# The engines' order planned anew from corrected durations and another set of urgencies, with one wait added

## The chip, the cores and the metric

One Trainium2 chip, one of its cores. The metric is device microseconds of one execution of the program; the time before is the median of three runs. A profile of one further execution was taken with the hardware profiler.

## What is computed

Two blocks on x of shape 8 x 512 x 128 in float32. Each block has an attention and a mixture of experts, both behind a modulated layer norm (shift, scale and gate come from c and wmod). Cut to what matters:

```python
# block 0, attention: linear attention, 16 heads of 8
q, k = elu(q) + 1, elu(k) + 1
out = (q @ (k^T v)) / (q . sum(k) + 1e-6);  out @ w_proj.T + b_proj
# block 0, experts: layer norm, 8 experts of 128 -> 512 -> 128, two per token
combine, idx = top2(softmax(xn @ Wg.T))
out = sum over the two of combine * (gelu(xn @ W1[e] + b1[e]) @ W2[e] + b2[e])
# block 1, attention: softmax attention, 8 heads, v of 128 per head, heads summed
p = softmax(q k^T / sqrt(16));  out = (p v).reshape(S, B, D, H).sum(-1)
# block 1, experts: 8 experts 128 -> 128, one per token, no gate weight
x + expert_w[argmax(x @ gate_w.T)] @ x
```

## The kernel before

The eight sequences are worked on as four pairs (PAIRS = 4) of 1024 tokens, eight tiles of 128. The work is cut into items, each on one engine and named by a kind, a pair (or batch, or head, or group) and a part: `("DVE", "bn2", 1, 0)` is VectorE's second norm item of block 0's experts for pair 1. The kinds begin with a for block 0's attention, b for its experts, c (and s1, mx, msp, mt, mtc, s2, ex, pv, pvo, fin, fil) for block 1's attention, d and en for its experts.

Those that the text speaks of: an1 (statistics of pair i of x) and an2 (normalising it), anx (adding the projection's bias to x on GpSimd), atr (transposes), aph and apk (elu), akx, anm and aot (linear attention), apr (projection and residual); bn1 and bn2 (norm), bn3 and bn4 (second norm, into z2), btr (transposes of z2), blg (logits), bgt (gates), brk (ranks and slots), bsc (scatter of the tokens to their slots by 16 indirect DMAs from GpSimd), bxl and bxt (a group of slots back in, and its transposes), bw, bh and by (weights, Gelu layer and second layer of one of 23 tiles per pair), byo and bga (store and gather of results); pk (a constant pattern for the scores); cst (stacks of q and k loaded), s1 and mx (scores and their maximum), s2 and ex (scores transposed and Exp); dn1, dn2 and en1 (norm), dtr (transposes), dx (a tile for all eight experts; VectorE masks, GpSimd sums), dy (the same with the sum on VectorE), ds and dst (residual and store). A norm's reciprocal root is taken on GpSimd (L717, L726), between two items of VectorE.

What sets the order is a planner that runs while the program is built. `plan()` lists the items with their durations (LENGTH, in us; where a kind is not in it, the number in `plan()` itself holds), what each waits for, and the PSUM banks that it takes. `arrange()` is a list scheduler: at each step every engine offers, of the items that can start within 0.1 us (NEAR) of its earliest one, the one of highest rank; the item that starts first is put in the order. The rank is the longest path to the end, in planned us, plus the kind's URGENCY. Items of one kind on one engine keep their order. Each engine then carries out its own list in that order; nothing of the planned times is in the program but this order, the choice of banks, and the fillers: in the opening (up to the first bh), where the plan sees TensorE idle for more than 0.7 us ahead of an item, it gets matmuls on an identity (L1315), 0.23 us of plan each:

```python
opening = ORDER["PE"][:ORDER["PE"].index(("bh", 0, 0)) + 1]
...
if it in opening and IDLE["PE", kind, i, j] > .7:
    keep_busy(min(IDLE["PE", kind, i, j] - .4, 12.0))
```

The waits are semaphores written out by hand in each engine's function. In VectorE's, apr ends with an addition that raises a_x, and bn1 waits for a_x before it reads x.

Of the kernel before, what the change touches and what calls it, by code (L numbers as in the profile page):

```python
# [8 lines left out]
ACT = mybir.ActivationFunctionType  # L9
# [40 lines left out]
def halves(i):  # L50
# [1 line left out]


LENGTH = {
    ('PE', 'pc'): 1.84, ('DVE', 'pc'): 0.44, ('PE', 'pm'): 2.0, ('ACT', 'pm'): 1.01, ('DVE', 'pvw'): 2.25,
    ('POOL', 'pk'): 8.3, ('DVE', 'an1'): 2.4, ('POOL', 'an1'): 1.78, ('DVE', 'an2'): 2.12, ('POOL', 'anx'): 2.91,
    ('PE', 'atr'): 1.5, ('ACT', 'atr'): 1.93, ('PE', 'aq'): 2.2, ('ACT', 'aq'): 2.59, ('DVE', 'aph'): 1.25,
    ('PE', 'akv'): 1.73, ('ACT', 'akv'): 1.58, ('DVE', 'apk'): 0.65, ('PE', 'akx'): 2.2, ('DVE', 'akx'): 0.75,
    ('PE', 'anm'): 1.09, ('DVE', 'anm'): 1.73, ('PE', 'aot'): 1.1, ('ACT', 'aot'): 1.02, ('PE', 'apr'): 2.1,
    ('DVE', 'apr'): 2.49, ('DVE', 'bn1'): 2.48, ('POOL', 'bn1'): 1.84, ('DVE', 'bn2'): 4.9, ('DVE', 'bn3'): 2.49,  # L60
    ('POOL', 'bn3'): 1.83, ('DVE', 'bn4'): 2.07, ('PE', 'btr'): 1.13, ('ACT', 'btr'): 1.34, ('PE', 'blg'): 2.33,
    ('DVE', 'blm'): 0.48, ('ACT', 'blg'): 0.26, ('DVE', 'blg'): 4.42, ('PE', 'brk'): 1.95, ('DVE', 'brk'): 4.15,
    ('POOL', 'bsc'): 4.8, ('DVE', 'bgt'): 0.57, ('PE', 'bgt'): 0.16, ('ACT', 'bgt'): 0.21, ('PE', 'bgb'): 1.94,
    ('DVE', 'bgb'): 1.22, ('PE', 'bxt'): 0.44, ('ACT', 'bxt'): 0.78, ('SP', 'bw'): 2.1, ('PE', 'bh'): 0.93,
    ('ACT', 'bh'): 1.14, ('PE', 'by'): 0.93, ('ACT', 'by'): 0.48, ('POOL', 'bga'): 4.73, ('DVE', 'bcm'): 1.05,
    ('DVE', 'bcb'): 2.44, ('DVE', 'cn1'): 1.64, ('POOL', 'cn1'): 3.43, ('DVE', 'cn2'): 2.6, ('POOL', 'cn2'): 4.8,
    ('DVE', 'cn3'): 1.55, ('POOL', 'cn3'): 3.38, ('DVE', 'cn4'): 3.0, ('PE', 'ctr'): 0.95, ('ACT', 'ctr'): 1.44,
    ('PE', 'cpq'): 1.74, ('ACT', 'cpq'): 1.48, ('DVE', 'cpq'): 1.32, ('POOL', 'cpt'): 3.24, ('PE', 'cpv'): 0.99,
    ('DVE', 'cpv'): 0.65, ('PE', 's1'): 0.45, ('DVE', 'mx'): 1.13, ('DVE', 'msp'): 0.8, ('PE', 'mt'): 0.32,
    ('PE', 's2'): 0.23, ('ACT', 'ex'): 0.49, ('PE', 'pv'): 1.03, ('ACT', 'pvo'): 0.58, ('PE', 'fin'): 1.0,  # L70
    ('DVE', 'fin'): 1.28, ('POOL', 'fin'): 4.82, ('DVE', 'dw'): 1.33, ('DVE', 'dn1'): 1.55, ('POOL', 'dn1'): 3.41,
    ('DVE', 'dn2'): 3.0, ('PE', 'dtr'): 1.06, ('ACT', 'dtr'): 1.87, ('PE', 'dlg'): 2.72, ('DVE', 'dlg'): 1.26,
    ('PE', 'dx'): 1.79, ('DVE', 'dx'): 1.22, ('POOL', 'dx'): 2.6, ('DVE', 'dy'): 2.2, ('PE', 'fil'): 0.98,
    ('DVE', 'fil'): 3.22, ('DVE', 'en1'): 2.48, ('POOL', 'en1'): 1.65,
}
LATENCY = {
    ('SP', 'bxl', 'PE', 'bxt'): 4.5, ('SP', 'cst', 'PE', 's1'): 8.5,
}
HOP = 0.1
URGENCY = {  # L80
    'an2': -80, 'anx': 40, 'aot': 10, 'apk': 10, 'bcb': -40, 'bcm': -160, 'bga': -40, 'bgt': 20, 'blm': -20,
# [3 lines left out]
}  # L85
NEAR = 0.1

# [277 lines left out]
def build(nc, io, out):  # L365
    ctx = ExitStack()
    with ctx:
# [106 lines left out]
        sq, pm = ab.take(E, E), ab.take(NT, E)  # L474
        tl, st8, en = ab.take(E), ab.take(E), ab.take(E)
        ex = ab.base[:, at:at + TILES * (E - 1)].rearrange("p (t e) -> p t e", t=TILES)
# [78 lines left out]
        def tiles(buf, pair):  # L555
            return buf[:, pair * NT:pair * NT + NT, :]
# [6 lines left out]
        def psum(kind, i=0, j=0):  # L563
            cls, n, _ = USE[kind, i, j]
            return bank(2 * n, 2) if cls == "pair" else bank(4 + n)
# [368 lines left out]
        def _(v):  # L934
# [53 lines left out]
            def normalise(kind, i, src, dst, done):  # L988
                n = NORMS.index(kind)
                v.wait_ge(rstd_ready[kind], i + 1)  # L990
                if kind in OWN_NORMS:
                    own.wait()
                for t in range(NT):
                    last = nc.vector.tensor_scalar(dst[:, t, :], src[:, t, :], mom[:, n, t, 0:1],  # L994
                                                   rstd[:, n, t:t + 1], ALU.subtract, ALU.mult)
                if done is None:
                    own.link(last)
                else:
                    last.then_inc(done, 1)
# [10 lines left out]
            for kind, i, j in ORDER["DVE"]:  # L1010
                it = kind, i, j
                if it in USE and kind != "bgt":
                    ps = psum(*it)
# [21 lines left out]
                if kind == "an2":  # L1035
                    if i:
                        v.wait_ge(a_oT, i)
                    normalise("an1", i, tiles(X, i), za, a_z)
                if kind == "aph":
                    emptied(v, "aq", i)  # L1040
# [58 lines left out]
                if kind == "blm":  # L1099
                    ps = psum("blg", i)  # L1100
# [463 lines left out]
```

## Time and profile before

| | us |
|---|---|
| median of 3 runs (712.08 to 717.42) | 714.04 |
| profiled execution | 715.12 |
| its span, first to last instruction | 713.4 |
| TensorE busy (matmuls) | 632.6 (89%) |
| VectorE busy | 517.7 (73%) |
| ScalarE busy | 376.3 (53%) |
| GpSimd busy | 330.9 (46%) |
| TensorE's mean granted clock | 0.964 of full speed |

The profile names the engines PE (TensorE; PEld is its weight load), DVE (VectorE), ACT (ScalarE), POOL (GpSimd) and SP (the queue that issues most transfers). Times in a timeline count from the span's first instruction. In brackets stands how long an engine was idle ahead of a row and what ended that. Matmuls are pipelined and their ends are modelled, so neighbouring rows can overlap by some tenths of a microsecond.

### The profile page before, as it was taken

Reading aid. Unit: us, or ns where it says so; the run is one execution under the profiler, and the core shown is the slowest. Engines: PE = TensorE matmul, PEld = TensorE weight load, DVE = VectorE, ACT = ScalarE, POOL = GpSimd, SP = SyncE. Lnnn points to the kernel's source line nnn. Section 1 sums busy time; section 2 is a strip of 40 time slices with the busy share of each in tenths; the row PEclk is TensorE's granted clock in tenths of the full one; section 3 lists DMA queues with packets and bytes.
Section 4 is the critical chain, followed back from the end, with each engine's and each line's share of the span. In section 5 each row is a group of like instructions: output and inputs, shape, how many; then the busy total and the mean of one; then the engine's idle time right before and its main releaser. Section 6 shows DMA issues by size and latency. Waiting matters only on the chain. (4 is left out here: it accounts for less than half of the span.)

```text
span 713.4 us, 11766 instructions
## 1 busy us (share of the span) xinstructions
PE 632.6 (89%) x3791; PEld 391.5 (55%) x3791; DVE 517.7 (73%) x1283; ACT 376.3 (53%) x848; POOL 330.9 (46%) x374
## 2 busy tenths in 40 slices
PE   8987887999799889998888997999899999997784
PEld 4655557997799789876643721332322333444241
DVE  6586947455477956345697588999798897588877
ACT  3332047568846566664388775676477569141010
POOL 5112386075568577787004355452231010869434
PEclk9999999999999999999899999999899999999899
DMA  8200435688777889999941525261425500010111
GB/s 334 92 1 1 142 107 174 175 280 286 246 228 253 258 265 301 319 284 316 273 164 60 110 87 114 75 121 43 60 68 111 83 7 1 0 30 0 30 30 29
DMA packets 40316, 99.18 MB, mean 139 GB/s; under 512 B 6352, under 2 KB 17424, under 8 KB 38720
## 3 DMA queue, kind: packets, MB, share of 16 engines
q1 hardware_dynamic: 35728, 89.71, 43.2%
q0 software_dynamic: 4096, 8.40, 3.7%
q8 instruction: 31, 0.51, 0.3%
q14 instruction: 29, 0.24, 0.1%
q10 hardware_dynamic: 432, 0.34, 0.1%
HBM read 76.20 MB, written 22.02 MB: 138 GB/s over the span
## 5 line engine op out<-in xcount | busy, mean ns | idle before, releaser
L913 ACT ACTIVATE bufa<-PS 128x512 f32<-128x512 f32 x256 | 135.0, 604 | 74.0 <-PE PS L1484 41.6
L1211 DVE TENSOR_REDUCE mxs<-PS 128x2 f32<-128x1024 f32 x128 | 151.1, 1220 | 29.7 <-PE PS L1469 29.1
L872 ACT ACTIVATE bufb<-PS,bufb 128x128 f32<-128x128 f32 x368 | 103.2, 377 | 66.3 <-PE PS L1435 66.1
L1435 PE MATMUL PS<-bufb 128*128 128x128 f32 x736 | 100.5, 284 | 12.4 <-DMA bufb<-in_experts_dram 10.7
L1443 PE MATMUL PS<-bufb 128*128 128x128 f32 x736 | 100.4, 282 | 6.0 <-ACT bufb L872 5.9
L1435 PEld LDWEIGHTS PS<-bufb 128*128 128x128 f32 x736 | 92.4, 197 | 19.4 <-issue 13.8
L1443 PEld LDWEIGHTS PS<-bufb 128*128 128x128 f32 x736 | 92.2, 196 | 11.7 <-ACT bufb L872 8.3
L751 POOL DMA_INDIRECT slots_in<-bufb x64 | 66.1, 1033 | 63.9 <-DVE bufb L1157 45.3
L1484 PE MATMUL PS<-stk 108*128 108x512 bf16 x256 | 84.4, 388 | 7.3 <-ACT bufa L913 4.2
L1469 PE MATMUL PS<-stk 96*128 96x512 bf16 x256 | 77.7, 392 | 5.9 <-DVE mxs L1211 4.9
L762 POOL DMA_INDIRECT bufb<-slots_out,bufb x64 | 62.3, 973 | 34.8 <-issue 30.0
L1519 PE MATMUL PS<-bufb 128*128 128x512 f32 x128 | 67.1, 673 | 10.1 <-DVE bufb L1278 5.2
L1494 PE MATMUL PS<-bufa,vv 128*32 128x512 f32 x512 | 68.5, 611 | 0.5 <-ACT bufa L913 0.5
L1484 PEld LDWEIGHTS PS<-stk 108*128 108x128 bf16 x256 | 23.8, 98 | 72.1 <-ACT bufa L913 48.9
L719 POOL TENSOR_TENSOR mom<-st 128x16 f32<-128x16 f32 x11 | 2.7, 244 | 105.6 <-DVE st L970 105.6
L1519 PEld LDWEIGHTS PS<-bufb 128*128 128x128 f32 x128 | 25.8, 212 | 46.4 <-issue 22.5
L717 POOL TENSOR_TENSOR rstd<-rstd,mhalf 128x8 f32<-128x8 f32 x13 | 23.5, 1811 | 52.7 <-DVE rstd L986 52.5
L1469 PEld LDWEIGHTS PS<-stk 96*128 96x128 bf16 x256 | 20.6, 99 | 47.4 <-DVE mxs L1211 23.1
L786 POOL TENSOR_TENSOR bufb<-bufb 128x512 f32<-128x512 f32 x24 | 31.3, 1302 | 30.6 <-DVE bufb L1278 30.6
L1315 PE MATMUL PS<-identb 128*128 128x512 bf16 x167 | 41.6, 396 | 2.2 <-POOL dm L679 2.2
L1278 DVE TENSOR_TENSOR bufb<-PS,bufb 128x1024 f32<-128x1024 f32 x24 | 29.2, 1221 | 13.4 <-PE PS L1519 10.1
L864 ACT ACTIVATE bufb<-PS,cols 128x512 f32<-128x512 f32 (+1 forms) x24 | 18.3, 770 | 20.5 <-PE PS L1428 20.3
(251 smaller groups left out, 956.7 us busy)
## 6 DMA issues: line engine op xcount, KB each, us to landing
bufb<-in_experts_dram SPq DMA_DIRECT2D x92, 514.0 KB, 4.8
stk<-split SPq DMA_DIRECT2D x56, 128.0 KB, 7.3
slots_out<-bufb SPq DMA_DIRECT2D x24, 256.0 KB, 5.5
split<-terms SPq DMA_DIRECT2D x8, 768.0 KB, 4.5
bufb<-slots_in SPq DMA_DIRECT2D x20, 256.0 KB, 3.4
slots_in<-hb SPq DMA_DIRECT2D x2, 1536.0 KB, 9.3
stk<-split SPq DMA_DIRECT2D x8, 384.0 KB, 4.6
X<-in_x_dram SPq DMA_DIRECT2D x4, 512.0 KB, 6.9
```

Source lines behind the costliest of these rows:

```text
L751: nc.gpsimd.indirect_dma_start(xs[i % 2], bass.IndirectOffsetOnAxis(ap=posi[i][:, k, t:t + 1], axis=0), z2[:, t, :], None).then_inc(sc_out ...
L762: nc.gpsimd.indirect_dma_start(yt[:, k, t, :], None, yd[i % 2], bass.IndirectOffsetOnAxis(ap=posi[i][:, k, t:t + 1], axis=0)).then_inc(ga_ ...
L872: last = nc.scalar.activation(hs[:, n % HR, fc, :], ps[:, P * fc:P * fc + P], ACT.Gelu_apprx_tanh, bias=ws[:, n % WR, F + fc:F + fc + 1])
L913: nc.scalar.activation(probs[:, i % PR, j, :], psum("s2", i, j), ACT.Exp, scale=DH1 ** -0.5)\
L1211: nc.vector.tensor_reduce(mxs[:, gr % 2, 2 * j:2 * j + 2, h], psum("s1", i, j).rearrange("p (c n) -> p c n", c=2), axis=AX.X, op=ALU.max)\
L1315: nc.tensor.matmul(bank(7), identb[:, :], identb[:, :].unsqueeze(1).broadcast_to([P, 4, P]), start=True, stop=True)
L1435: last = nc.tensor.matmul(ps[:, P * fc:P * fc + P], ws[:, n % WR, P * fc:P * fc + P], xq[:, q % 2, P * x:P * x + P], start=True, stop=True)
L1443: last = nc.tensor.matmul(y, hs[:, n % HR, fc, :], ws[:, n % WR, W2AT + D * fc:W2AT + D * fc + D], start=(fc == 0), stop=(fc == FC - 1))
L1469: last = nc.tensor.matmul(ps[:, S * (c % 2):S * (c % 2) + S], qst[b % 2][0:KS, h, P * c:P * c + P], kst[b % 2][0:KS, h, :], start=True, st ...
L1484: nc.tensor.matmul(ps, kst[b % 2][0:KM, h, P * c:P * c + P], qst[b % 2][0:KM, h, :], start=True, stop=True).then_inc(c_s2x, 1)
L1494: last = nc.tensor.matmul(bank(7)[32 * hh:32 * hh + 32, :], vv[:, b % 3, j, 4 * (i % 2) + hh, :], probs[:, n % PR, hh, :], start=(j == 0), ...
L1519: last = nc.tensor.matmul(ps[:, 512 * e2:512 * e2 + 512], xTd[i % 2][:, P * j:P * j + P], expT[:, 4 * e2:4 * e2 + 4, :].rearrange("p e d - ...
```

## The change

Of the 98 durations in the planner's list 70 stay. Three entries go (PE aq, DVE bn2, DVE en1), so that the number in `plan()` holds for them (1.8, 4.7, 2.6), ACT mt is added, and 24 get another value, most of them on TensorE. The 38 urgencies become a set of 31; a kind that is in neither has 0. One wait is added for an2. Of LENGTH the diff below shows the entries that change, one to an entry, without eight that change by 0.01 or 0.02 and with aq, bn2 and en1 as removed:

```diff
 LENGTH = {
-    ('PE', 'pm'): 2.0,   ('PE', 'atr'): 1.5,  ('PE', 'aq'): 2.2,   ('PE', 'akx'): 2.2,
-    ('PE', 'anm'): 1.09, ('PE', 'aot'): 1.1,  ('PE', 'apr'): 2.1,  ('PE', 'btr'): 1.13,
-    ('PE', 'blg'): 2.33, ('PE', 'dtr'): 1.06, ('PE', 'dlg'): 2.72, ('DVE', 'bn4'): 2.07,
-    ('DVE', 'bn2'): 4.9, ('DVE', 'cn2'): 2.6, ('DVE', 'cn4'): 3.0, ('DVE', 'dn2'): 3.0,
-    ('DVE', 'dy'): 2.2,  ('DVE', 'en1'): 2.48, ('POOL', 'en1'): 1.65,
+    ('PE', 'pm'): 1.8,   ('PE', 'atr'): 0.95, ('PE', 'akx'): 1.85, ('PE', 'anm'): 1.0,
+    ('PE', 'aot'): 0.95, ('PE', 'apr'): 1.9,  ('PE', 'btr'): 0.95, ('PE', 'blg'): 1.75,
+    ('PE', 'dtr'): 0.9,  ('PE', 'dlg'): 1.8,  ('DVE', 'bn4'): 2.4, ('DVE', 'cn2'): 2.3,
+    ('DVE', 'cn4'): 2.6, ('DVE', 'dn2'): 2.8, ('DVE', 'dy'): 2.55, ('ACT', 'mt'): 0.55,
+    ('POOL', 'en1'): 1.9,
...
 URGENCY = {
-    'an2': -80, 'anx': 40, 'aot': 10, 'apk': 10, 'bcb': -40, 'bcm': -160, 'bga': -40, 'bgt': 20, 'blm': -20,
-    'bn1': -10, 'bn3': 20, 'bn4': -80, 'btr': -10, 'bw': -10, 'bxl': 20, 'byo': 10, 'ckp': 20, 'cn2': -10, 'cn3': -40,
-    'cn4': -80, 'cpt': -20, 'cpv': 10, 'cst': 80, 'cto': 20, 'dl': 40, 'dlg': -10, 'dn1': -20, 'dn2': -40, 'ds': -10,
-    'dst': -40, 'dtr': -40, 'dw': -80, 'ex': 40, 'fin': 20, 'mt': 40, 'mtc': 10, 'pk': 160, 'pm': -10,
+    'an2': 20, 'anm': 10, 'anx': 40, 'aph': 160, 'atr': -40, 'bcb': -40, 'bcm': 20, 'bn3': -40, 'btr': 160, 'bxl': 20,
+    'byo': 40, 'ckp': 40, 'cn2': 40, 'cn4': -80, 'cpt': -10, 'cst': 40, 'ctr': -10, 'dn1': -80, 'dn2': 160, 'dy': -160,
+    'en1': 10, 'ex': -10, 'fil': -10, 'fin': 10, 'msp': 10, 'mtc': 160, 'mx': 160, 'ps': 20, 'pv': -10, 'pvo': -10,
+    'pvw': -160,
 }
...
                 if kind == "an2":
                     if i:
                         v.wait_ge(a_oT, i)
+                        v.wait_ge(a_x, i)
                     normalise("an1", i, tiles(X, i), za, a_z)
```

## Rows read from the trace of the kernel before

**Rows 1.** The page's head: the span.
```profile
span 713.4 us, 11766 instructions
```

**Rows 2.** Stages: busy (x count) of PE, PEld, DVE, ACT, POOL; clock, DMA share, GB/s.
```profile
0.00:109.40 109.40, 92.91 (x482) 60.11 (x483) 75.22 (x268) 31.66 (x57) 44.66 (x60) 0.98 0.32 113
109.40:200.00 90.60, 81.32 (x660) 77.31 (x657) 50.13 (x170) 67.50 (x174) 44.52 (x39) 0.98 0.74 234
200.00:320.00 120.00, 112.46 (x890) 103.49 (x889) 75.95 (x245) 72.07 (x211) 85.70 (x97) 0.99 0.87 275
320.00:440.00 120.00, 103.56 (x629) 60.02 (x627) 86.74 (x151) 77.81 (x169) 48.90 (x53) 0.96 0.57 162
440.00:600.00 160.00, 152.13 (x830) 49.56 (x831) 142.60 (x261) 107.51 (x201) 40.74 (x46) 0.97 0.35 69
600.00:713.40 113.40, 90.26 (x311) 40.97 (x308) 87.02 (x189) 19.70 (x40) 66.33 (x81) 0.91 0.08 19
```

**Rows 3.** Groups by line: busy us, mean ns | idle ahead, its releaser. The fillers.
```profile
L1315 PE MATMUL PS<-identb 128*128 128x512 bf16 x167 | 41.6, 396 | 2.2 <-POOL dm L679 2.2
```

**Rows 4.** Groups by line and shape: the addition at the end of apr.
```profile
L1079 DVE TENSOR_TENSOR X<-X,bufa 128x1024 f32<-128x1024 f32 x4 | 4.9, 1225 | 0.1
```

**Rows 5.** Timeline of VectorE: start, duration, line; an1(2), bn2(0), bn4(0), bn2(1).
```profile
44.97 1.64 DVE L979 BATCH_NORM_STATS2 st<-X 128x6 f32<-128x128 f32 x8
...
47.37 2.14 DVE L994 TENSOR_SCALAR stk<-X,mom,rstd 128x128 f32<-128x128 f32 x8
...
56.68 4.42 DVE L994 TENSOR_SCALAR bufb<-stk,mom,rstd 128x128 f32<-128x128 f32 x8 [0.92 <-POOL rstd L717]
...
111.96 2.14 DVE L994 TENSOR_SCALAR hb<-X,mom,rstd 128x128 f32<-128x128 f32 x8 [3.07 <-issue]
```

**Rows 6.** Timeline of TensorE: btr(0), blg(0), the ranking brk(0), btr(1).
```profile
61.25 1.80 PE L1392 MATMUL PS<-identf,bufb 128*128 128x128 f32 x8 [4.00 <-DVE bufb L994]
...
65.59 1.85 PE L1398 MATMUL PS<-cols,vv 128*128 128x8 f32 x16
...
74.37 0.44 PE L1405 MATMUL PS<-bufb 128*128 128x72 f32 x2 [0.56 <-DVE bufa L1068]
...
125.47 1.20 PE L1392 MATMUL PS<-identf,bufb 128*128 128x128 f32 x8 [2.55 <-DVE bufb L994]
```

**Rows 7.** Timeline of GpSimd: anx(1), the pattern pk, two reciprocal roots.
```profile
57.14 2.34 POOL L739 TENSOR_TENSOR X<-X,bufa 128x1024 f32<-128x1024 f32 x1
...
102.27 1.79 POOL L728 MEMSET rest<- 12x2048 bf16 x1
...
110.20 3.30 POOL L717 TENSOR_TENSOR rstd<-rstd,mhalf 128x8 f32<-128x8 f32 x2
```

**Rows 8.** Waits of TensorE: total us, times, longest.
```profile
PE PS L1435 <- DMA bufb<-in_experts_dram: 10.7, 8, 3.2
```

**Rows 9.** The tail: dn2(3), dtr(3); VectorE's waits from 660 us on.
```profile
664.30 3.90 DVE L994 TENSOR_SCALAR bufb<-X,mom,rstd 128x128 f32<-128x128 f32 x8
...
681.16 1.04 PE L1506 MATMUL PS<-identf,bufb 128*128 128x128 f32 x8
...
DVE bufb L1287 <- PE PS L1519: 3.7, 6, 1.1
DVE bufb L1278 <- PE PS L1519: 2.2, 1, 2.2
```

**Rows 10.** ScalarE from 363 us: stage, groups of table loads, the first load.
```profile
363.00:411.00 48.00, 42.68 (x277) 23.93 (x275) 35.37 (x74) 39.62 (x78) 14.03 (x20) 1.00 0.38 95
...
L913 ACT ACT_TABLE_LOAD x4 | 5.1, 1283 | 0.1
L872 ACT ACT_TABLE_LOAD x3 | 3.8, 1283 | 0.1
...
363.17 1.28 ACT L913 ACT_TABLE_LOAD   x1
364.47 1.08 ACT L913 ACTIVATE bufa<-PS 128x512 f32<-128x512 f32 x2
```

More of the change, by code:

```diff
@@ L54 @@
 LENGTH = {
-    ('PE', 'pc'): 1.84, ('DVE', 'pc'): 0.44, ('PE', 'pm'): 2.0, ('ACT', 'pm'): 1.01, ('DVE', 'pvw'): 2.25,
+    ('PE', 'pc'): 1.84, ('DVE', 'pc'): 0.44, ('PE', 'pm'): 1.8, ('ACT', 'pm'): 1.01, ('DVE', 'pvw'): 2.25,
     ('POOL', 'pk'): 8.3, ('DVE', 'an1'): 2.4, ('POOL', 'an1'): 1.78, ('DVE', 'an2'): 2.12, ('POOL', 'anx'): 2.91,
-    ('PE', 'atr'): 1.5, ('ACT', 'atr'): 1.93, ('PE', 'aq'): 2.2, ('ACT', 'aq'): 2.59, ('DVE', 'aph'): 1.25,
-    ('PE', 'akv'): 1.73, ('ACT', 'akv'): 1.58, ('DVE', 'apk'): 0.65, ('PE', 'akx'): 2.2, ('DVE', 'akx'): 0.75,
@@ L59 @@
[L59 to L73, printed above, removed]
@@ L74 @@
-    ('DVE', 'fil'): 3.22, ('DVE', 'en1'): 2.48, ('POOL', 'en1'): 1.65,
+    ('PE', 'atr'): 0.95, ('ACT', 'atr'): 1.93, ('ACT', 'aq'): 2.59, ('DVE', 'aph'): 1.25, ('PE', 'akv'): 1.73,
+    ('ACT', 'akv'): 1.58, ('DVE', 'apk'): 0.65, ('PE', 'akx'): 1.85, ('DVE', 'akx'): 0.75, ('PE', 'anm'): 1.0,
+    ('DVE', 'anm'): 1.73, ('PE', 'aot'): 0.95, ('ACT', 'aot'): 1.02, ('PE', 'apr'): 1.9, ('DVE', 'apr'): 2.49,
+    ('DVE', 'bn1'): 2.48, ('POOL', 'bn1'): 1.84, ('DVE', 'bn3'): 2.49, ('POOL', 'bn3'): 1.83, ('DVE', 'bn4'): 2.4,
@@ new lines @@
+    ('PE', 'btr'): 0.95, ('ACT', 'btr'): 1.34, ('PE', 'blg'): 1.75, ('DVE', 'blm'): 0.48, ('ACT', 'blg'): 0.26,
+    ('DVE', 'blg'): 4.42, ('PE', 'brk'): 1.95, ('DVE', 'brk'): 4.15, ('POOL', 'bsc'): 4.8, ('DVE', 'bgt'): 0.57,
+    ('PE', 'bgt'): 0.16, ('ACT', 'bgt'): 0.21, ('PE', 'bgb'): 1.93, ('DVE', 'bgb'): 1.22, ('PE', 'bxt'): 0.44,
+    ('ACT', 'bxt'): 0.78, ('SP', 'bw'): 2.1, ('PE', 'bh'): 0.92, ('ACT', 'bh'): 1.14, ('PE', 'by'): 0.92,
+    ('ACT', 'by'): 0.48, ('POOL', 'bga'): 4.73, ('DVE', 'bcm'): 1.05, ('DVE', 'bcb'): 2.44, ('DVE', 'cn1'): 1.64,
@@ new lines @@
+    ('POOL', 'cn1'): 3.43, ('DVE', 'cn2'): 2.3, ('POOL', 'cn2'): 4.8, ('DVE', 'cn3'): 1.55, ('POOL', 'cn3'): 3.38,
+    ('DVE', 'cn4'): 2.6, ('PE', 'ctr'): 0.95, ('ACT', 'ctr'): 1.44, ('PE', 'cpq'): 1.74, ('ACT', 'cpq'): 1.48,
+    ('DVE', 'cpq'): 1.32, ('POOL', 'cpt'): 3.24, ('PE', 'cpv'): 0.99, ('DVE', 'cpv'): 0.65, ('PE', 's1'): 0.45,
+    ('DVE', 'mx'): 1.13, ('DVE', 'msp'): 0.8, ('PE', 'mt'): 0.32, ('ACT', 'mt'): 0.55, ('PE', 's2'): 0.22,
+    ('ACT', 'ex'): 0.5, ('PE', 'pv'): 1.02, ('ACT', 'pvo'): 0.58, ('PE', 'fin'): 1.0, ('DVE', 'fin'): 1.28,
@@ L75 @@
+    ('POOL', 'fin'): 4.82, ('DVE', 'dw'): 1.33, ('DVE', 'dn1'): 1.55, ('POOL', 'dn1'): 3.41, ('DVE', 'dn2'): 2.8,
+    ('PE', 'dtr'): 0.9, ('ACT', 'dtr'): 1.87, ('PE', 'dlg'): 1.8, ('DVE', 'dlg'): 1.26, ('PE', 'dx'): 1.77,
+    ('DVE', 'dx'): 1.22, ('POOL', 'dx'): 2.6, ('DVE', 'dy'): 2.55, ('PE', 'fil'): 0.98, ('DVE', 'fil'): 3.2,
+    ('POOL', 'en1'): 1.9,
 }
```

## The prediction

> **What bounds the kernel now.** I read the span first, then the busy time of each engine by stages, then the timelines of the stages in which TensorE has gaps, and last the lists of waits. The profiled execution took 715.12 us, its span is 713.4 us [rows 1], so 1.7 us lie around the span; the median of the three runs is 714.04 us, 1.1 us less. My sum is made against 715.12 us and then moved by those 1.1 us.
>
> In the table by stages [rows 2] the reader should see that TensorE is the engine to count. Its busy times add up to 92.91 + 81.32 + 112.46 + 103.56 + 152.13 + 90.26 = 632.64 us, and 41.6 us of that is filler [rows 3], matmuls that compute nothing. So 591.0 us is work that any order must do, and 713.4 - 591.0 = 122.4 us is not work: 16.5 us of gaps and the fillers (all of which stand before 109.4 us) in the opening, 9.3 us of gaps up to 200 us, 7.5 + 16.4 + 7.9 = 31.8 us up to 600 us, and 23.1 us in the last 113.4 us. A new order can win only there, or in the clock, whose mean is 0.91 in the last stage and 0.96 to 0.99 elsewhere [rows 2].
>
> **The change, part by part.** It edits three things: durations and urgencies that the planner reads, and one wait. Every engine's instructions stay the same in kind and number (the count of fillers apart); what moves is who stands ahead of whom, on all five queues. I did not have the new order, so I work from which items change places by their urgency, and bound what each can bring.
>
> *The wait.* The normalising pass an2 of VectorE, pair 1 on, now waits for a_x, a semaphore that VectorE itself raises at the end of apr. It is needed only where an2 stands directly behind apr, so the new order does that somewhere; before, bn1 stood between and waited for the same. Queued behind it is the rest of VectorE's order, and TensorE's transposes (atr) after that. The row of L1079 is a wait of the same kind, VectorE for its own last result: 0.1 us in four times [rows 4]. Three times 0.03 us is nothing.
>
> *The opening chain, from bn1(0) to the slots of pair 0.* bn2(0) starts at 47.37 us because the statistics an1(2) (from 44.97) were put in while bn1's reciprocal root was out on GpSimd; that is 2.4 us. bn4(0) takes 4.42 us where the same eight instructions take 2.14 in bn2 [rows 5]. Its transposes then find TensorE after 4.00 us of idle time and take 1.80 us, and the ranking matmul waits behind the anm pass of pair 1, whose two halves stand ahead of the ranking on VectorE as well (1.73 us each in the planner's list) [rows 6]. an2 rises from -80 to +20 and aph from 0 to +160, so the attention items of pair 1 come earlier and should be out of the way by the time of the ranking. Gain: at most 2.4 + 3.5 = 5.9 us, at least none, since the planner never leaves VectorE idle for an item that is about to be ready. I take half, -3 us. Some of the planner's durations are now nearer to the rows (the logits blg were 2.33, are 1.75, the row says 1.85 [rows 6]), some are not: bn4 went from 2.07 to 2.4, and the row says 4.42; its transposes btr went from 1.13 to 0.95, and the row says 1.80. For TensorE's short items on this chain the correction moves its idle time hardly at all, as its next item moves with them; I cost the change in the number of fillers at nothing, hidden in the gaps where TensorE waits for VectorE or ScalarE. If that cover goes, each filler is 0.25 us (41.6 / 167) [rows 3].
>
> *The pattern pk on GpSimd.* Its urgency falls from +160 to 0. Before, it stands directly behind the scatters of pair 0, runs from 102.27 to 110.2 us, and the reciprocal roots of bn1(1) and an1(3) come behind it, at 110.20 [rows 7]; bn2(1) starts at 111.96 [rows 5]. Nothing needs the pattern until the attention of the second layer. So bn2(1) can start 110.20 - 102.27 = 7.9 us earlier. This is the one move whose sign I hold to be sure. What it is worth is less: TensorE works on pair 0's experts meanwhile. Of the 9.3 us of gaps before 200 us, 2.55 us is the wait for bn4(1) at 125.47 [rows 6], and the table's 81.32 us of work in 90.6 us says that the rest is spread thin. Bounds: 0 and -7.9 us; I take -3 us, just over the one gap that it feeds directly.
>
> *The middle, 200 to 600 us.* cst falls from 80 to 40, byo and ckp rise, ex falls from +40 to -10, mx rises to +160. On SP's queue a store or stack load with a wait, put ahead of expert weights, holds the weights up; TensorE waited 10.7 us for them in eight times [rows 8]. On TensorE the work is 368 us of 400. I see no direction. Bounds: a quarter of the gaps back, -8 us, or the wait for weights doubled, +10.7 us. I take -1 us, for the better durations.
>
> *The tail.* The transposes of pair 3 (dtr) start on TensorE at 681.16 us, 13 us after its normalising pass dn2 (664.30 and 3.90 us long) is done, behind tiles of pair 2 [rows 9]. dn2 rises from -40 to +160, dy falls to -160, and dy's duration is corrected from 2.2 to 2.55. VectorE sets the end here; in the last stretch it waited for TensorE for 3.7 + 2.2 = 5.9 us [rows 9]. Bounds: -5.9 us, or two more passes as long as 4.42, +4.6 us. I take -2 us.
>
> Sum: -3 - 3 - 1 - 2 = -9 us; 715.12 - 9 = 706.1 us for a profiled execution, **705.0 us** for the median.
>
> **A rule beside it.** While bn4(0) ran, GpSimd's addition anx ran from 57.14 for 2.34 us [rows 7], and bn4 was 4.42 - 2.14 = 2.28 us too long. The Trainium skill (SBUF — State Buffer, section SBUF: two separate sides) says that VectorE in its two-port mode and GpSimd share one port pair as an exclusive lock, held for the whole instruction by whoever starts first. The trace agrees: the stretch is one GpSimd instruction, not a share of it. The planner knows nothing of it, and anx is still tied to the end of bn3's root, so it still meets bn4.
>
> **The rivals.**
> (a) *Collisions eat the gain.* VectorE has 24 normalising passes of eight instructions. If the new order puts four more of them on the path beside GpSimd's additions, 4 x 2.28 = 9.1 us come back: 714 us. For it: dn2's urgency puts it among GpSimd's sums in the tail. Against it: from 320 to 600 us GpSimd is busy only 48.90 + 40.74 = 89.6 us of 280 [rows 2].
> (b) *TensorE takes it all.* The gaps close in the opening and open again at the weights or at the clock, since 591 us of work stay: about 714 us. For it: in the weights' stage DMA is at 0.87 [rows 2]. Against it: that stage still has 7.5 us of gaps only partly due to weights.
> (c) *The other side: ScalarE swaps tables.* From 363 to 411 us it alternates between Gelu for the last experts and Exp for the first scores, and is busy 39.62 us of 48, with a load of 1.28 us at each change, seven of them in this stretch [rows 10]. ex has lost its urgency against bh. The slack is 48 - 39.62 = 8.4 us, so from 8.4 / 1.30 = 6 more loads on, ScalarE is the bound; 13 more cancel my 9 us. With 20 more the stage costs 20 x 1.30 - 8.4 = +17.6 us: 705.0 + 17.6 = 723 us. Against it: if pair 3's experts come earlier, fewer alternate with scores. The Trainium skill (ScalarE: Activation LUTs, section What ACT_TABLE_LOAD costs) puts a switch at about 2.66 us with its drain; the trace shows the next activation 1.30 us after the load began [rows 10], so the row is used. By the page's figure those 20 would give an estimated 750 us.
>
> **How the numbers follow.** The forecast gets 0.55 (own range 697 to 712), (a) 0.12, (b) 0.18, (c) 0.15. One per cent is about what a measurement of this kernel can tell from no change, so the bounds are 706.9 and 721.2 us. Seven in ten of the forecast's share lie below 706.9: 0.39. With (a), (b), the rest of the forecast and a quarter of (c) the middle is 0.50; slower 0.11. The range goes from 697, all four steps near their better bounds by half, to 721, where (c) begins to weigh.
>
> **What would show it.** Right: no memset or select of pk ahead of the second reciprocal root after the scatters; bn2(1) before 106 us; the first expert matmul before 109.4 us; the gaps of TensorE up to 200 us below 24 us without fillers; dtr of pair 3 before 681 us counted from the end of fil. Wrong: more than seven table loads where Gelu and Exp meet, more waits for expert weights than 10.7 us, or the pass bn4 or dn2 stretched more often than before. The weakest term is the middle: it holds the largest gaps and I know no sign for it.

## The result, and the profile after

The changed kernel takes 723.14 us (median of 12 executions, 717.23 to 728.88), the kernel before 714.34 us beside it; the ratio is 1.0102, 95% interval 1.0073 to 1.0132. It is about 1% slower, where 705 us was forecast. The profiled execution took 724.93 us, its span is 723.2 us against 713.4 [rows 1]. Executions of one kernel lie apart by 1% either way, and the longer ones have the lower mean clock (the kernel before: 708 us at 0.976, 717 at 0.955); so a profile says where time can go, and the ratios say how much.

The table by stages of the changed kernel, to be held against [rows 2] (same columns, the last stage 9.6 us longer):

```profile
0.00:109.40 109.40, 96.65 (x504) 61.26 (x505) 76.83 (x265) 33.21 (x59) 45.77 (x61) 0.98 0.32 115
109.40:200.00 90.60, 79.59 (x644) 75.89 (x643) 54.17 (x189) 61.97 (x165) 43.72 (x38) 0.94 0.71 228
200.00:320.00 120.00, 107.70 (x861) 99.51 (x861) 77.84 (x232) 73.42 (x212) 85.38 (x96) 0.99 0.84 267
320.00:440.00 120.00, 107.61 (x662) 62.33 (x664) 86.64 (x152) 75.00 (x169) 47.70 (x53) 0.96 0.58 169
440.00:600.00 160.00, 144.74 (x752) 51.44 (x748) 138.19 (x258) 94.29 (x178) 54.80 (x66) 0.94 0.36 72
600.00:723.00 123.00, 100.94 (x395) 42.85 (x386) 93.48 (x192) 35.31 (x67) 54.59 (x64) 0.90 0.07 18
```

The stages up to 440 us are even in sum. From 440 to 600 us TensorE is busy 144.74 us where it was 152.13, at a clock of 0.94 where it was 0.97, and ScalarE, which works on the scores there, 94.29 where it was 107.51: the softmax has fallen behind. The groups that answer to [rows 3], [rows 8] and [rows 10]:

```profile
L1316 PE MATMUL PS<-identb 128*128 128x512 bf16 x175 | 44.5, 402 | 2.2 <-POOL dm L679 2.2
```

```profile
PE PS L1393 <- DVE bufb L994: 11.6, 2, 8.3
PE PS L1436 <- DMA bufb<-in_experts_dram: 11.1, 6, 4.2
```

```profile
L913 ACT ACT_TABLE_LOAD x2 | 2.6, 1283 | 0.0
L872 ACT ACT_TABLE_LOAD x2 | 2.6, 1283 | 0.0
```

There are eight more fillers, about as much waiting for expert weights as before (11.1 us against 10.7), and four table loads from 363 to 411 us instead of seven. The wait of 8.3 us for bn4, in the first line of the second view, belongs to the first place below.

**Two places in the timelines.** The first is the pattern pk. VectorE and then GpSimd of the changed kernel, bn2(1) and pk (the first row of each view, then what stands beside it):

```profile
103.33 5.40 DVE L994 TENSOR_SCALAR hb<-X,mom,rstd 128x128 f32<-128x128 f32 x8 [3.68 <-issue]
108.76 1.23 DVE L1092 TENSOR_TENSOR hb<-hb,modb 128x1024 f32<-128x1024 f32 x1
110.02 2.81 DVE L1093 TENSOR_TENSOR hb<-hb,modb 128x1024 f32<-128x1024 f32 x1
```

```profile
101.55 3.31 POOL L717 TENSOR_TENSOR rstd<-rstd,mhalf 128x8 f32<-128x8 f32 x2
104.79 1.79 POOL L728 MEMSET rest<- 12x2048 bf16 x1
106.73 5.02 POOL L730 TENSOR_SCALAR_AFFINE_SELECT rest<-rest 12x2048 bf16<-12x2048 bf16 x2
111.90 2.71 POOL L732 TENSOR_SCALAR_AFFINE_SELECT rest<-rest 12x2048 bf16<-12x2048 bf16 x1
```

The roots now stand ahead of pk, and bn2(1) starts at 103.33 us instead of 111.96 [rows 5]. But its eight instructions take 5.40 us instead of 2.14 and its last product 2.81 instead of 1.23, beside pk. bn3(1) starts at 116.15 us, before at 116.66: 8.6 us of lead are 0.5 us one item later. On TensorE the new order has put btr(1) three expert products earlier (behind by(0,3) instead of bh(0,6)), while bn4(1), which it waits for, is done no earlier. So btr(1) starts half a microsecond before its old time, and TensorE idles 8.28 us ahead of it instead of 2.55 [rows 6]:

```profile
124.95 1.94 PE L1393 MATMUL PS<-identf,bufb 128*128 128x128 f32 x8 [8.28 <-DVE bufb L994]
```

The second is where the softmax loses time: cn2(3) on VectorE, cpt(4) on GpSimd, and TensorE.

```profile
450.51 4.73 DVE L994 TENSOR_SCALAR Hb<-X,mom,rstd 128x128 f32<-128x128 f32 x8 [0.38 <-POOL rstd L726]
455.16 1.22 DVE L1212 TENSOR_REDUCE mxs<-PS 128x2 f32<-128x1024 f32 x1
```

```profile
450.38 1.03 POOL L774 CAST terms<-rest 128x1024 bf16<-128x1024 f32 x1
451.48 2.14 POOL L775 TENSOR_TENSOR terms<-rest,terms 128x1024 bf16<-128x1024 f32 x1
```

```profile
456.44 0.90 PE L1470 MATMUL PS<-stk 96*128 96x512 bf16 x2 [2.75 <-DVE mxs L1212]
...
476.04 0.60 PE L1470 MATMUL PS<-stk 96*128 96x512 bf16 x2 [1.32 <-DVE mxs L1212]
477.36 2.17 PE L1470 MATMUL PS<-stk 96*128 96x512 bf16 x4 [0.71 <-DVE rest L1198]
479.71 0.59 PE L1476 MATMUL PS<-identb,mxt 128*12 128x128 bf16 x4 [0.18 <-DVE mxs L1212]
480.97 1.03 PE L1470 MATMUL PS<-stk 96*128 96x512 bf16 x2 [0.67 <-ACT stk L906]
```

cn2(3) was put ahead of the maxima mx(24) that TensorE's score banks wait for, and is stretched to 4.73 us beside cpt(4). Then mt(6), which releases the next score products s2, stands behind scores that wait for VectorE one by one: its maxima were ready at 471.1 us, it starts at 479.71, and the pair of matmuls that takes 0.60 us takes 1.03.

Last, seven more of the expert items of pairs 0 to 2 (24 against 17: five tiles dx, one dtr, one dlg) stand ahead of the last softmax product. With the lost time that moves the end of the softmax: fil(3,0) starts at 665.46 us instead of 645.53. Behind it there are 57.74 us to the end of the span instead of 67.87. So + 19.93 - 10.13 = + 9.80 us, the whole difference of the spans. Of the 19.9 us the seven items are 5 x 1.88 + 1.04 + 1.9 = 12.3 by their rows at full clock, and 7.6 us is lost.

### The profile page after: what moved, and what is told of

It reads as the page before. It is cut to its first block and busy times, and to the rows that moved or that the text cites. A ratio compares the mean times of both kernels' runs of the same rounds, so it can differ in the third digit from the quotient of the medians.

```text
span 723.2 us, 11781 instructions
## 1 busy us (share of the span) xinstructions
PE 637.2 (88%) x3799; PEld 393.3 (54%) x3799; DVE 527.2 (73%) x1283; ACT 373.2 (52%) x846; POOL 332.0 (46%) x374
## 5 line engine op out<-in xcount | busy, mean ns | idle before, releaser
L872 ACT ACTIVATE bufb<-PS,bufb 128x128 f32<-128x128 f32 x368 | 103.3, 375 | 78.7 <-PE PS L1436 78.5
L1436 PE MATMUL PS<-bufb 128*128 128x128 f32 x736 | 101.0, 284 | 12.5 <-DMA bufb<-in_experts_dram 11.1
L1436 PEld LDWEIGHTS PS<-bufb 128*128 128x128 f32 x736 | 92.3, 197 | 22.5 <-issue 18.3
L1444 PEld LDWEIGHTS PS<-bufb 128*128 128x128 f32 x736 | 91.0, 195 | 11.4 <-ACT bufb L872 9.4
L1520 PE MATMUL PS<-bufb 128*128 128x512 f32 x128 | 65.3, 645 | 7.4 <-DVE bufb L1279 4.1
L1485 PEld LDWEIGHTS PS<-stk 108*128 108x128 bf16 x256 | 23.8, 100 | 70.1 <-ACT bufa L913 44.6
L1316 PE MATMUL PS<-identb 128*128 128x512 bf16 x175 | 44.5, 402 | 2.2 <-POOL dm L679 2.2
L1520 PEld LDWEIGHTS PS<-bufb 128*128 128x128 f32 x128 | 24.6, 201 | 38.0 <-issue 21.6
L717 POOL TENSOR_TENSOR rstd<-rstd,mhalf 128x8 f32<-128x8 f32 x13 | 22.0, 1692 | 49.5 <-DVE rstd L986 49.4
L1316 PEld LDWEIGHTS PS<-identb 128*128 128x128 bf16 x175 | 17.9, 103 | 22.6 <-issue 5.5
```

The source lines that it names most:

```text
L872: last = nc.scalar.activation(hs[:, n % HR, fc, :], ps[:, P * fc:P * fc + P], ACT.Gelu_apprx_tanh, bias=ws[:, n % WR, F + fc:F + fc + 1])
L1316: nc.tensor.matmul(bank(7), identb[:, :], identb[:, :].unsqueeze(1).broadcast_to([P, 4, P]), start=True, stop=True)
L1436: last = nc.tensor.matmul(ps[:, P * fc:P * fc + P], ws[:, n % WR, P * fc:P * fc + P], xq[:, q % 2, P * x:P * x + P], start=True, stop=True)
L1444: last = nc.tensor.matmul(y, hs[:, n % HR, fc, :], ws[:, n % WR, W2AT + D * fc:W2AT + D * fc + D], start=(fc == 0), stop=(fc == FC - 1))
L1485: nc.tensor.matmul(ps, kst[b % 2][0:KM, h, P * c:P * c + P], qst[b % 2][0:KM, h, :], start=True, stop=True).then_inc(c_s2x, 1)
L1520: last = nc.tensor.matmul(ps[:, 512 * e2:512 * e2 + 512], xTd[i % 2][:, P * j:P * j + P], expT[:, 4 * e2:4 * e2 + 4, :].rearrange("p e d - ...
```

## The experiments

The planner was given the old durations and urgencies beside the new ones, and a list of stretches: the order of one plan up to the planned start of an item, then that of the other. The wait on a_x and every engine's instructions but the fillers stay; the order differs. The opening has 175 fillers where the changed kernel's order stands and 167 where the old one does, but 162 in middle_new, stall_short and pk_free, whose idle times were planned with the old durations. All ratios are to the kernel before.

**1. Which part of the order.**

```diff
-        ORDER, USE, IDLE = arrange(*plan())
+        ORDER, USE, IDLE = spliced("new", "old", ('PE', 'fin', 0, 0))   # head_new_tail_old
+        ORDER, USE, IDLE = spliced("old", "new", ('PE', 'fin', 0, 0))   # head_old_tail_new
```

> The planner's new order up to the point where it starts fin of pair 0 (about 446 us), the old order for everything behind it; the wait on a_x stays. Theory T (what is lost is lost behind 446 us: expert tiles of pairs 0 and 1 go into the softmax of pair 3, whose end moves 20 us back, and the chain fil, en1, dn2(3), dtr, dlg, dx, ds of pair 3 stands bare at the end): 713 to 717 us, as before. Rival S (the loss was made in the opening and the weights' stage, pk beside bn2(1) and the work that went behind it, and only comes out at the end): 720 us or more.

> The other way round: the old order up to fin of pair 0, the new one behind it. Theory T: 720 to 725 us, with the last softmax group's end near 660 us, where before has it at 643 us, and the gaps of TensorE behind the end of fil as large as in after. Rival S: 712 to 716 us.

The first took 714.6 us, 0.9988 (0.9953 to 1.0024), the second 725.76 us, 1.0147 (1.0096 to 1.0198). The loss lies behind 446 us, in the order; the opening, the weights' stage and the wait cost nothing in sum, and win nothing (0.9953 to 1.0024). head_new_tail_old has the changed kernel's order up to there, so the two can be laid over each other. In it cn2(3) stands later, with nothing beside it:

```profile
468.22 2.14 DVE L1051 TENSOR_SCALAR Hb<-X,mom,rstd 128x128 f32<-128x128 f32 x8
```

Stages of head_new_tail_old, then of the changed kernel:

```profile
446.00:464.00 18.00, 17.23 (x99) 5.72 (x101) 14.88 (x27) 11.50 (x24) 11.10 (x12) 1.00 0.38 92
464.00:490.00 26.00, 25.78 (x142) 8.69 (x136) 25.24 (x55) 19.80 (x38) 14.08 (x20) 1.00 0.46 92
```

```profile
446.00:464.00 18.00, 15.04 (x82) 5.65 (x86) 15.96 (x33) 10.88 (x22) 14.77 (x14) 0.91 0.38 91
464.00:490.00 26.00, 22.89 (x114) 8.34 (x106) 23.83 (x47) 13.14 (x26) 7.11 (x11) 0.87 0.47 92
```

In 44 us TensorE is busy 5.1 us less, and at a lower clock. To add both up, I counted each item that TensorE had done with the lower quartile of its own durations. How far the changed kernel's work is behind that of head_new_tail_old, in us of such work (stall_short is experiment 3; its profile was 3.6 us late at 440 us already):

```
at us                440   460   480   500   560   640   668-670
changed kernel       0.3   3.0   6.4   6.9  11.3   9.1     0.3
head_old_tail_new   -1.6   3.0   6.6   7.9  12.3  10.2     1.0
stall_short          3.6   4.9   7.3  12.6  13.6  12.8     8.2
```

head_old_tail_new, which has the changed kernel's order behind 446 us, loses as much. There cn2(3) also stands ahead of the maxima, but it waited longer for its root, met nothing on GpSimd and took 2.13 us:

```profile
453.72 2.13 DVE L1051 TENSOR_SCALAR Hb<-X,mom,rstd 128x128 f32<-128x128 f32 x8 [1.70 <-POOL rstd L783]
```

So the stretch of cn2(3) by GpSimd is not needed for the loss.

**2. Five urgencies back, and stalls taken out by hand.** The first line is new_five_back, which puts pair 0's tiles behind 60 of the 64 pv again. The others move single items of the changed kernel, each behind the item named last: the next two lines are cn2_later, the rest (with the other seven of s2(24) and s2(25), between s1(29,0) and s1(31,0)) mt_earlier, and all of them cn2_and_mt.

```diff
+    'pv': 0, 'dtr': -40, 'dlg': -10, 'mt': 40, 'mx': 0,
+    ('DVE', ('cn2', 3, 0), ('mx', 25, 1)),
+    ('DVE', ('cn3', 3, 0), ('mx', 28, 0)),
+    ('PE', ('mt', 6, 0), ('s1', 28, 1)),
+    ('ACT', ('mt', 6, 0), ('ex', 23, 3)),
+    ('DVE', ('mtc', 6, 0), ('mx', 28, 1)),
+    ('PE', ('s2', 24, 0), ('pv', 5, 3)),
...
```

> The changed kernel with five urgencies as before (pv 0, dtr -40, dlg -10, mt 40, mx 0; the rest new). By the plan's order the expert tiles of pair 0 then stand behind 60 of the 64 pv again, where the change has them behind 41 to 54; the opening and the weights' stage keep the new order up to about 300 us. Theory T: 713 to 717 us. Rival P (not those tiles, but the normalising passes of VectorE beside GpSimd's sums in the softmax stage, cn2(3) at 450 us above all): 719 us or more.

> The changed kernel with two items moved on VectorE only: the normalising pass cn2(3) behind mx(25,1) instead of ahead of mx(24,0), so that it no longer runs beside GpSimd's cpt(4), and cn3(3) behind mx(28,0). By the head and tail runs the loss is made behind 446 us; TensorE's work in head_new_tail_old is ahead of the changed kernel's by 3.0 us at 460 us, where cn2(3) took 4.73 us and TensorE waited 2.75 us. Theory P1 (that collision is one of two causes): 3 us less than the changed kernel, about 720 us, and last softmax group 3 us earlier. Rival E (the end hangs on the chain behind fil and on how many expert tiles go into the softmax, not on such stalls): 722 to 724 us.

> The changed kernel with the transposition of group 6's maxima earlier: mt(6) behind s1(28,1) on TensorE and behind ex(23,3) on ScalarE, mtc(6) behind mx(28,1) on VectorE, and the eight score products s2(24) and s2(25) that wait for it spread between s1(29,0) and s1(31,0). In the changed kernel TensorE has nothing but scores that wait for VectorE's maxima from 472 to 482 us, its clock is 0.57 from 476 to 484 us, and its work falls 5.0 us further behind head_new_tail_old (lag 3.0 at 468, 8.0 at 484). Theory P2: 5 us less, about 718 us. Rival E: 722 to 724 us.

> Both of these moves together in the changed kernel. Theory P (stalls of TensorE in 446 to 484 us are the loss): 8 us less, 714 to 716 us, with no expert tile moved back. Rival E: 721 us or more.

Measured: new_five_back 1.0178 (1.0128 to 1.0228), cn2_later 1.0216 (1.0157 to 1.0275), mt_earlier 1.0158 (1.0106 to 1.021), cn2_and_mt 1.0156 (1.0101 to 1.0211). None came down, so neither putting tiles back in this way nor moving single items is a cure. new_five_back loses work in the softmax too: from 440 to 480 us TensorE is busy 32.60 us, in the changed kernel 34.07. In cn2_later and cn2_and_mt cn2(3) took 2.13 us, and the time stayed. What came in its place, the trace of cn2_and_mt shows; VectorE, GpSimd, TensorE:

```profile
469.95 2.10 DVE L1298 CAST mxt<-mxs 128x16 bf16<-128x16 f32 x1
```

```profile
467.21 2.38 POOL L856 TENSOR_TENSOR wa<-wa,modb 128x1024 f32<-128x1024 f32 x1
469.67 2.34 POOL L857 TENSOR_TENSOR X<-X,wa 128x1024 f32<-128x1024 f32 x1
```

```profile
472.83 0.59 PE L1553 MATMUL PS<-identb,mxt 128*12 128x128 bf16 x4 [3.86 <-DVE mxt L1301]
```

With cn2(3) moved, GpSimd's fin(0) runs later and meets the small casts msp(6): one of 0.16 us (in head_new_tail_old) takes 2.10, and TensorE waits 3.86 us for mt(6), which had just been moved forward. The collision changed its partner. In mt_earlier alone the profiled execution needed 272.5 us from fin(0) to the end, the changed kernel 277.1, as expected, but its median doesn't show it. Whether these two items are what the stretch loses, and how much each costs, stays open.

**3. Stalls and early tiles apart.** Whole stretches of order instead of items.

```diff
+        spliced(('new', ('PE', 'fin', 0, 0)), ('old', ('PE', 'pv', 9, 3)), ('new', None))   # middle_old
+        spliced(('new', ('PE', 'pv', 9, 3)), ('old', None))                                 # middle_new
+        spliced(('new', ('PE', 'fin', 0, 0)), ('old', ('PE', 'mt', 7, 0)), ('new', None))   # middle_old_short
+        spliced(('new', ('PE', 'mt', 7, 0)), ('old', None))                                 # stall_short
```

> The new order up to fin of pair 0 (446 us), the old order from there to the last pv of the tenth group (about 545 us), and the new order again behind it: the expert tiles of pairs 0 and 1 stand where the change puts them, early, between the softmax of pair 3. Theory W (the loss is TensorE's work lost between 446 and 560 us, 11 us against head_new_tail_old, and the place of the tiles costs nothing): 714 to 717 us, with the work of TensorE level with head_new_tail_old at 545 us. Rival E (the early tiles push the last softmax group back, and the chain of 57.7 us from fil to the end stands bare): 721 us or more.

> The other half: the new order up to the last pv of the tenth group (about 547 us), the old order behind it, so that the expert tiles go behind the softmax as before. Theory W: 721 us or more, since the lost work is not won back. Rival E: 714 to 717 us, since 13 us of slack stand ahead of the transposes of pair 3 in the old order.

> As middle_old, but the old order only from 446 us to the transposition of the maxima of group 7 (about 482 us), in which the changed kernel lost 8.0 of its 11 us. Theory W with both causes in this stretch: 715 to 718 us. If the loss is as large behind it: 720 us or more.

> The new order up to the transposition of the maxima of group 7 (about 490 us), the old order behind it: against head_new_tail_old it has the new order in 446 to 490 us only, with cn2(3) beside cpt(4) and the late mt(6), and no expert tile moved. Theory W: 6 to 9 us more than head_new_tail_old, 721 to 724 us. Rival E (such stalls are hidden by the 13 us of slack ahead of dtr(3)): 714 to 717 us.

middle_old: 1.0128 (1.0079 to 1.0177). middle_new: 1.0256 (1.0203 to 1.0309). middle_old_short: 1.0114 (1.008 to 1.0147). stall_short: 1.0178 (1.014 to 1.0216). Against head_new_tail_old's 0.9988, the new order of 446 to 490 us alone costs 1.9%, some 13 us, with no tile moved: in stall_short fil(3,0) starts 210.0 us behind fin(0) instead of 198.8, and 70.0 us follow as in head_new_tail_old (71.0). The 13 fillers that its opening lacks can have no part in these 11.2 us. So the rival that the slack ahead of dtr(3) hides such stalls fell. But the new order behind 545 us, with the early tiles and without that stretch, costs 1.4% (middle_old), so the theory that only lost work counts fell too. The two don't add: together, in the changed kernel, they make 1.0%, and with the old order in the stretch up to 482 us it is 1.1% still (middle_old_short). The table above fits that, from one profile of each kernel. The changed kernel is 11.3 us behind at 560 us and about even at 668: its early tiles keep TensorE busy up to the end of the softmax (20.00 of 20 us from 640 to 660 us), where head_new_tail_old, its softmax over, is busy 15.51. From 668 us the changed kernel still needs 55.2 us and head_new_tail_old 47.6, since the first has only the chain of pair 3 left.

**4. The bare chain and its clock.** Fillers as in the opening also behind fil(3,0), from 0.7 us of planned idle time on (tail_fill_more: from 0.4).

```diff
             opening = ORDER["PE"][:ORDER["PE"].index(("bh", 0, 0)) + 1]
+            opening += ORDER["PE"][ORDER["PE"].index(('fil', 3, 0)):]
```

> The kernel before with fillers (matmuls that compute nothing, 0.23 us each by the planner's count) also behind fil of pair 3, wherever the plan has TensorE idle for more than 0.7 us: ahead of fil(3,1), dtr(2), dlg(2), dx(2,3), dlg(3) and dx(3,7). In head_new_tail_old, which has the same order there, each idle time of about 2 us is followed by matmuls at half speed: dlg(3) takes 2.92 us and dx(3,0) 3.76 us, where dlg(2) and dx(2,2) at full speed take 1.9. Theory L (low clock behind such gaps is a part of the end that the chain pays): 3 to 5 us less than before, 709 to 711 us. Rival H (the chain waits for VectorE, TensorE's speed is hidden): 713 to 716 us.

> The same in the changed kernel. There dtr(3) takes 1.95 us, dlg(3) 3.56, dx(3,0) 3.76, dx(3,1) 2.88 and dx(3,7) 3.41, some 6.8 us more than at full speed, on the chain that sets the end. Theory L: 4 to 6 us less than the changed kernel, 717 to 719 us. Rival H: 722 to 725 us.

> middle_old with the fillers of tail_fill_old behind fil(3,0). Its executions took 717.5 and 719.8 us with a profile's clock of 0.96 and 722 to 726 us with 0.95. If that difference is lost behind fil, at low clock on the bare chain: 709 to 713 us. If it is lost ahead of fil: 717 us or more.

> The kernel before with more fillers behind fil(3,0) than tail_fill_old: from 0.4 us of planned idle time on, up to 0.15 us short of it. If the clock can be kept up further: 707 to 710 us. If fillers begin to stand in the way of the chain: 711 us or more.

tail_fill_old (the kernel before, with fillers): 710.64 us, 0.9931 (0.9896 to 0.9965), faster than both kernels. tail_fill_new: 719.35 us, 1.0066 (1.0037 to 1.0094), where the changed kernel has 1.0102. middle_old_fill: 0.9988 (0.9958 to 1.0019), where middle_old has 1.0128. tail_fill_more: 0.9952 (0.9919 to 0.9984), no better than the first.

The profiles show where the fillers act. Behind the start of fil(3,0) the old order takes 67.1 to 71.9 us at a granted clock of 0.82 to 0.90 (seven profiles without these fillers), and with them 67.0 us at 0.95 and 0.96 (two). The new order takes 55.0 to 57.8 us at 0.79 to 0.87 (eight), and with them 52.8 us at 0.94 (two). So low clock on the bare chain is a part of what the new order behind 545 us costs. It is not all: the fillers help the kernel before too, and with fillers in both, middle_old_fill is still 0.6% above tail_fill_old, with intervals that just meet. TensorE in the tail of the changed kernel (dtr, dlg, dx of pair 3), then of tail_fill_old:

```profile
685.93 1.94 PE L1507 MATMUL PS<-identf,bufb 128*128 128x128 f32 x8 [2.39 <-DVE bufb L994]
689.99 3.56 PE L1512 MATMUL PS<-cols,bufb 128*128 128x8 f32 x16 [2.11 <-ACT bufb L928]
693.40 8.15 PE L1520 MATMUL PS<-bufb 128*128 128x512 f32 x12
...
712.20 3.41 PE L1520 MATMUL PS<-bufb 128*128 128x512 f32 x4 [2.17 <-DVE bufb L1292]
```

```profile
677.68 1.04 PE L1507 MATMUL PS<-identf,bufb 128*128 128x128 f32 x8
678.55 1.67 PE L1316 MATMUL PS<-identb 128*128 128x512 bf16 x7
680.83 1.92 PE L1512 MATMUL PS<-cols,bufb 128*128 128x8 f32 x16 [0.60 <-ACT bufb L928]
682.61 7.09 PE L1520 MATMUL PS<-bufb 128*128 128x512 f32 x12
...
700.34 1.98 PE L1520 MATMUL PS<-bufb 128*128 128x512 f32 x4 [1.52 <-DVE bufb L1291]
```

middle_old once more, for its profile:

> The kernel of middle_old once more, for its profile: its profiled execution took 717.5 us and its others 722 to 726. The theory of stalls says that a slower execution loses the same work of TensorE behind other idle times at lower clock, ahead of the last softmax group or behind it; which, this profile shows, if it is one of the slower ones.

It took 719.84 us, 2.3 more than the first profile of this kernel; its work was 2.6 us behind that profile's at 440 us and 5.0 at 640, ahead of fil. So it shows a loss spread over the span, and what the executions of 722 us and more lost stays open.

**5. What the earlier bn2(1) is worth.**

```diff
+    pool.insert(pool.index(("an1", 3, 0)) + 1, ("pk", 0, 0))        # old_pk_late: the kernel before
+    ('POOL', ('pk', 0, 0), ('anx', 2, 0))                           # pk_clear: head_new_tail_old
+    if kind == "pk": p.wait_ge(b_z, 2)                              # pk_free: pk_clear and this wait for bn4(1)
```

> The kernel before, every order as it was, but pk on GpSimd behind the reciprocal roots bn1(1) and an1(3) instead of ahead of them. By the prediction's step bn2(1) starts 7.9 us earlier at most (here VectorE still does the anm pass first, so some 3 us earlier) and the time falls by about 3 us: 711 us. By theory T bn2(1) runs beside pk and takes about 9.5 us where it took 4.7: bn3(1) no earlier than before within 2 us, and the time within 2 us of 714.

> head_new_tail_old with pk on GpSimd behind anx(2) instead of ahead of the root bn3(1): bn2(1) then runs from 103.3 us with no long instruction of GpSimd beside it and should take 4.7 us where it took 9.5. Forecast's step (bn2(1) 7.9 us earlier is worth 3 us once it isn't stretched): 711 us. Rival B (TensorE had other work, the gain is lost again before 446 us whatever bn2(1) does): within 1 us of head_new_tail_old, 714 to 715 us.

> pk_clear with one wait more: GpSimd begins pk only when bn4(1) is done, since in pk_clear pk no longer ran beside bn2(1) but beside bn4(1), which took 10.8 us. Now neither is stretched by pk: bn2(1) about 4.7 us from 103, bn4(1) at most 4.5 us from 115, the transposes btr(1) on TensorE at 120 to 121 us where every other kernel has them at 125 to 126. If the forecast's step was right in worth (3 us or more for 5 us on that chain): 709 to 712 us. If TensorE has other work and the gain goes before 446 us: within 2 us of head_new_tail_old, 713 to 716 us.

old_pk_late: 1.0009 (0.9974 to 1.0044); bn2(1) from 107.90 us, and its eight instructions take 6.97 us beside pk. pk_clear: 1.0008 (0.9972 to 1.0045); bn2(1) takes 2.14 us again, and pk has found bn4(1) instead. pk_free: 712.59 us, 0.9962 (0.992 to 1.0005). bn4(1) of pk_clear; bn2(1) of pk_free:

```profile
115.27 10.84 DVE L1059 TENSOR_SCALAR bufb<-hb,mom,rstd 128x128 f32<-128x128 f32 x8 [1.81 <-POOL rstd L782]
```

```profile
106.75 2.14 DVE L1061 TENSOR_SCALAR hb<-X,mom,rstd 128x128 f32<-128x128 f32 x8 [2.79 <-issue]
```

In pk_free TensorE idled 2.87 us ahead of btr(1), in pk_clear 9.61 and in the changed kernel 8.28. Its work was 2.3 us behind head_new_tail_old at 80 us, where the orders are the same, and 4.4 us ahead at 440. But middle_old_short, which has head_new_tail_old's order up to 446 us with pk where the change puts it, was 5.3 us ahead at 440, so that lead can't be put down to pk. Against head_new_tail_old's 0.9988 the ratio is 0.3% lower, 2 us, within both intervals. What bn2(1) and bn4(1) are worth when neither is stretched, nothing or the forecast's 3 us, stays open.

## Why the prediction was wrong

The terms ahead of 446 us, the opening and pk, were to bring - 6 us; head_new_tail_old has - 0.1%, about - 1 us. The terms behind it, the tail and most of the middle, were to bring up to - 3 us; head_old_tail_new has + 1.5%, about + 10 us. That second group gave the result its sign.

**The wait** at nothing: nothing speaks against it. head_new_tail_old holds it, at 0.9988.

**The opening** at - 3: not shown. In the profile the first expert matmul starts at 107.83 us instead of 109.46, but that is luck of one execution. Eleven more profiles with the same opening and 175 fillers have it between 106.37 and 112.20 us, and five with the old opening between 106.12 and 109.46. In five of the twelve it comes at 111.75 us or later, and in these the granted clock from 62 to 80 us is 0.62, in the other seven 0.81 to 0.91, with the old opening 0.91 to 1.00. The step priced no clock there. Its 2.4 us weren't won either: bn2(0) starts at 47.18 us instead of 47.37, and bn4(0) at 57.69 instead of 56.68.

**The pattern pk**, "the one move whose sign I hold to be sure", at - 3: failed. The start of bn2(1) came out as said (103.3, "before 106 us"), but the step priced a start and left the duration at 4.7 us: pk beside it made it 9.5, and the gap on TensorE that the step meant to feed grew from 2.55 to 8.28 us. The pass took 5.40, 6.97 and 10.84 us beside pk, 4.73 beside cpt(4), where 2.14 is the time alone. In the Trainium skill (SBUF — State Buffer, section SBUF: two separate sides) VectorE in its two-port mode and GpSimd share one port pair as an exclusive lock; that rule stood in the same text, and I had used it for bn4(0) and anx only. These rows agree with it, but not every meeting does: beside the reciprocal roots of GpSimd (1.65 us each) and its indirect DMAs the pass took 2.13 to 2.23 us. With pk beside a normalising pass the step brought nothing that shows (old_pk_late 1.0009, pk_clear 1.0008, each known to 0.4%).

**The sign of the gaps** up to 200 us, "below 24 us without fillers", came true (12.75 + 11.01 = 23.8) and meant nothing: it was met with more fillers and, from 109.4 to 200 us, a clock of 0.94 instead of 0.98. In this profile the other four signs of being right came true too, and of those of being wrong only the wait for weights, by 0.4 us; bn4 and dn2 were stretched four times instead of six. The signs watched starts and counts, not what these are worth.

**The middle**, 200 to 600 us, at - 1: this term failed. It was named the weakest, but its bounds were built on expert weights and on a share of gaps. What happened is the order among the scores: the new order of 446 to 490 us alone costs 1.9%, some 13 us (stall_short), more than the bound of + 10.7. In its profile TensorE waits for maxima behind a normalising pass and with mt(6) behind scores; that these two are the cause is not shown, since moving them away left the time as it was.

**The tail** at - 2: the sign "dtr of pair 3 before 681 us counted from the end of fil" came true (20.5 us behind the start of fil(3,0) instead of 35.6), and the stretch behind fil is 10.1 us shorter, past the bound of - 5.9. But it is shorter since tiles were moved ahead of fil, which the step didn't count against the softmax. What they left bare is a chain with idle times of 2 us on TensorE, and from dtr(3) to the end of dlg(3) the granted clock was 0.50, the lower of its two levels (1.2 of 2.4 GHz). No term of the sum priced that; by tail_fill_old fillers there are worth 0.7% even in the kernel before.

**The rivals.** Tables, the only one on the side where the result lies: fell, four loads instead of seven. Collisions: they did eat the pk step, but not as the rival has it. Seven of the 24 passes took more than 3 us before and seven after, all 24 together 67.9 and 70.1 us, and the loss in the scores came without a stretched cn2(3) as well. TensorE takes it all: for the part ahead of 446 us that fits as well as the collision does, and pk_free doesn't settle it; behind 446 us the time got worse, which it doesn't explain.

## What to carry to other kernels

A move on one engine is priced with what runs beside it at the new place: beside long passes of GpSimd one of 2.1 us became 4.4 to 10.8, and taking one meeting away made the next. An order that brings work forward also takes it from where it covered a chain; look at what the chain's idle times do to TensorE's clock, and try fillers there before another order. And two faults that each cost over 1% can cost 1% together, so undo them apart and together before one is named the cause.

## What the runs showed of the hardware that was not expected

The same idle time does not always bring the low clock. Ahead of dlg(3) TensorE waited 2.11 us in three kernels; the sixteen matmuls behind it then took 1.97 us in the kernel before (granted clock 0.94), 2.92 in head_new_tail_old (0.62) and 3.56 in the changed kernel (0.50), where an idle time of 2.39 us stood ahead of dtr(3) too:

```profile
684.31 1.97 PE L1511 MATMUL PS<-cols,bufb 128*128 128x8 f32 x16 [2.11 <-ACT bufb L928]
```

```profile
683.12 2.92 PE L1569 MATMUL PS<-cols,bufb 128*128 128x8 f32 x16 [2.11 <-ACT bufb L985]
```

And a short instruction pays for a long neighbour: bn4(1) in pk_clear lost 8.7 us to anx and pk, and a cast of 16 columns in cn2_and_mt 1.9 us.
